# A transformer layer for eight batches: value tile 1 behind the projection's first chunks, and the shift of a layer norm from a mean taken apart

**Trace summary.** How to read it: one execution, slowest core, us unless ns; L and a number is a source line. 1 busy time by engine, 2 the same in 40 slices (tenths; PEclk the granted TensorE clock), 3 DMA queues, 4 the chain that set the end, 5 groups by cost and what they waited for, 6 DMA issues and landing times. The chain is left out here.

```text
span 1229.8 us, 24353 instructions
## 1 busy us (share of the span) xinstructions
PE 1137.4 (92%) x9076; PEld 619.2 (50%) x9076; DVE 961.0 (78%) x2734; ACT 748.3 (61%) x1398; POOL 607.8 (49%) x715
## 2 busy tenths in 40 slices
PE   6867789999999999999999999999999999986997
PEld 4424444555455554555445554555545554554443
DVE  4887878779797888779887887878887897878534
ACT  5658745676376754776476754666466754577380
POOL 2151515961389315971379414991269612882261
PEclk9978799999999999999999999999999999998999
DMA  9451240122411331212401332213401222002100
GB/s 350 104 171 30 60 118 1 36 61 62 120 23 22 82 102 52 37 42 72 129 9 30 70 105 67 37 31 83 129 6 32 61 70 77 2 11 48 40 10 35
DMA packets 110330, 80.75 MB, mean 66 GB/s; under 512 B 69537, under 2 KB 95105, under 8 KB 109059
## 3 DMA queue, kind: packets, MB, share of 16 engines
q1 hardware_dynamic: 110211, 79.19, 24.7%
HBM read 29.63 MB, written 8.39 MB: 31 GB/s over the span
## 5 line engine op out<-in xcount | busy, mean ns | idle before, releaser
L1616 POOL TENSOR_TENSOR rstd<-veps,mhalf 128x1 f32<-128x1 f32 (+1 forms) x104 | 60.9, 585 | 416.0 <-DVE veps L1303 292.2
L526 PE MATMUL gen<-x2T,t1T 128*128 128x512 f16 x1024 | 240.1, 379 | 3.3 <-ACT x2T L845 1.8
L925 ACT ACTIVATE probs<-score 128x512 f16<-128x512 f32 x360 | 189.7, 527 | 87.8 <-PE score L617 87.8
L1102 DVE TENSOR_TENSOR probs<-score,probs 128x512 f16<-128x512 f32 x360 | 199.5, 595 | 38.6 <-ACT score L927 38.2
L574 PE MATMUL down<-t2T,hT 128*128 128x512 f16 x960 | 218.7, 379 | 0.0
L927 ACT ACTIVATE score<-score 128x512 f32<-128x512 f32 x360 | 192.4, 535 | 0.0
L526 PE MATMUL gen<-xT,wa 128*128 128x512 f16 x672 | 159.1, 388 | 4.2 <-DVE mx L1225 3.7
L526 PEld LDWEIGHTS gen<-x2T,t1T 128*128 128x128 f16 x1024 | 95.5, 97 | 107.2 <-ACT x2T L845 4.4
L1225 DVE CUSTOM_DVE_ANT_0 score<-score,mask_rows 128x512 f32<-128x512 f32 (+3 forms) x312 | 143.2, 522 | 0.0
L574 PEld LDWEIGHTS down<-t2T,hT 128*128 128x128 f16 x960 | 89.7, 98 | 97.0
L1652 POOL TENSOR_TENSOR acc<-acc,acc_add 128x512 f32<-128x512 f32 x105 | 133.2, 1269 | 8.2
(11 more groups left out here) (187 smaller groups left out, 1780.9 us busy)
## 6 DMA issues: line engine op xcount, KB each, us to landing
qk<-qkn SPq DMA_DIRECT2D x360, 64.0 KB, 2.0
xo<-x SPq DMA_DIRECT2D x8, 1024.0 KB, 5.6
out<-xn SPq DMA_DIRECT2D x31, 256.0 KB, 2.3
hT<-x SPq DMA_DIRECT2D x7, 1024.0 KB, 6.5
hT<-w_fc SPq DMA_DIRECT2D x4, 1024.0 KB, 16.2
hT<-w_down SPq DMA_DIRECT2D x4, 1024.0 KB, 4.9
t2T<-w_qk SPq DMA_DIRECT2D x4, 512.0 KB, 8.1
probs<-w_v SPq DMA_DIRECT2D x1, 1024.0 KB, 11.0
```

Source lines behind the costliest of these rows:

```text
L526: mm = nc.tensor.matmul(bank[:, :], a, b, start=(start and n == 0), stop=(stop and n == len(pairs) - 1))
L925: nc.scalar.activation(probs[:, h % 2, HI, 512 * i:512 * i + n], bank[:, 0:n], ACT.Exp, scale=1.0 / S_UP)
L1102: return V.tensor_tensor(out, whole, hi, ALU.subtract)
```

**Old kernel.**

- time, median of 3 runs: 1231.47 us (1228.82 to 1231.59)
- time of the profiled execution: 1231.59 us
- its span: 1229.8 us
- TensorE matmul busy: 1137.4 us (92%)
- VectorE busy: 961.0 us (78%)
- ScalarE busy: 748.3 us (61%)
- GpSimd busy: 607.8 us (49%)
- mean granted TensorE clock: 0.977
- second operation of GpSimd's power (`shift<-mv,rstd`, 128 times): 33.1 us, mean 264 ns

**Computes.**

```python
def _layernorm(x, axis=-1, eps=1e-05):
    m = jnp.mean(x, axis=axis, keepdims=True)
    v = jnp.var(x, axis=axis, keepdims=True)
    return (x - m) / jnp.sqrt(v + eps)

...
    # attention
    qkv = x @ w_attn + b_attn
    ...
    attn = jax.nn.softmax(scores, axis=-1) * E ** (-0.5)
    o = jnp.einsum('bhts,bhsd->bhtd', attn, v)
    o = o.transpose(0, 2, 1, 3).reshape(B, T, E)
    return o @ w_proj + b_proj
...
    # feed-forward; bitlinear has a layer norm of its own ahead of the product
    h = bitlinear(x, w_fc)
    h = jax.nn.gelu(h, approximate=False)
    return bitlinear(h, w_proj)
...
    x = x + _layernorm(_L0_attn_ref(_layernorm(x, axis=-1), ...), axis=-1)
    x = x + _layernorm(_L0_ffn_ref(_layernorm(x, axis=-1), ...), axis=-1)
```

**Modification.** At the end of an iteration TensorE multiplies value tile 1 after the first three chunks of the projection of tiles 0 and 1, not before them. ScalarE takes the last feed-forward tile's normalisation (`final(3)`) before its copy of value tile 1, not after it. In every set of statistics VectorE computes the negative mean from `bn_stats` itself, in one operation ahead of `bn_aggr`; GpSimd multiplies it with `rstd` in one `tensor_tensor`, where it had one `tensor_scalar` for each tile (four where all four tiles of the input are normalised together).

```diff
--- before.py
+++ after.py
@@ -202,6 +202,7 @@
         bn = sb("bn", [PARTS, 4, TB, 6], f32)
         mv = sb("mv", [PARTS, 4, TB, 2], f32)
         veps = sb("veps", [PARTS, 4, TB], f32)
+        negm = sb("negm", [PARTS, 4, TB], f32)
         rstd = sb("rstd", [PARTS, 4, TB], f32)
         shift = sb("shift", [PARTS, 4, TB], f32)
         h_negm = sb("h_negm", [PARTS, TB], f32)
@@ -813,10 +814,10 @@
                         ffn_down(*pieces[0])
 
                 if here:
+                    project(0, 0, EC - 1)
+                    project(1, 0, EC - 1)
                     if nxt:
                         values(1)
-                    project(0, 0, EC - 1)
-                    project(1, 0, EC - 1)
                     project(0, EC - 1, EC)
                     project(1, EC - 1, EC)
                     project(2, 0, EC)
@@ -1074,9 +1075,10 @@
                     outputs_high(EC - 1)
                     if nxt:
                         values(0)
-                        values(1)
                     if prev and nxt:
                         final(3)
+                    if nxt:
+                        values(1)
                     normalise2(0)
                     normalise2(1)
                     x2_turned(0)
@@ -1240,6 +1242,8 @@
 
                 def moments(ln, tb):
 
+                    V.tensor_scalar(negm[:, ln, tb:tb + 1], bn[:, ln, tb, 1:2], bn[:, ln, tb, 4:5], -0.5,
+                                    ALU.add, ALU.mult)
                     V.bn_aggr(mv[:, ln, tb, :], bn[:, ln, tb, :]).then_inc(mv_done[ln], 1)
 
                 def terms(ln, tbs, *var_ops):
@@ -1616,10 +1620,8 @@
                     P.tensor_tensor(rstd[:, ln, tbs], veps[:, ln, tbs], mhalf[:, 0:width], ALU.pow
                                     ).then_inc(ln_pow[ln], 1)
                     pool.wait_ge(ln_pow[ln], n)
-                    for tb in range(tbs.start, tbs.stop):
-                        op = P.tensor_scalar(shift[:, ln, tb:tb + 1], mv[:, ln, tb, 0:1], rstd[:, ln, tb:tb + 1], -1.0,
-                                             ALU.mult, ALU.mult)
-                    op.then_inc(ln_shift if ln == LF else ln_ready[ln], 1)
+                    P.tensor_tensor(shift[:, ln, tbs], negm[:, ln, tbs], rstd[:, ln, tbs], ALU.mult
+                                    ).then_inc(ln_shift if ln == LF else ln_ready[ln], 1)
                     if ln == LF:
                         pool.wait_ge(ln_shift, n)
                         P.tensor_tensor(shift[:, LF, tbs], shift[:, LF, tbs],
```

**Estimate beforehand.** TensorE was taken to wait at batch ends for VectorE's chain: 0.75 + 0.5 - 0.1, about 1.1 us at seven ends, 7.7 us. Less 0.8 at the start and a little elsewhere: 6.5 us more, 1238.0 us, range 1232.0 to 1242.0.

**Effect.** Change in run time: +0.98%.

The changed kernel takes 1241.95 us (1239.49 to 1243.93), against 1230.65 us for the kernel before in the same series. The ratio of the two kernels' runs is 1.0098, with a 95% interval of 1.0083 to 1.0113; by the two medians alone it would be 1.0092. The profiled execution took 1239.58 us, with a span of 1237.9 us.

What follows compares the result with a forecast made beforehand.

Steps and rivals of the forecast that it cites:

- What bounds an iteration's end: At each batch's end TensorE waits for a chain through VectorE: statistics, GpSimd's power, ScalarE's normalisation, first turn (weight load idle 0.31 us).
- The low half of value tile 1 moves onto that chain: At each of seven batch ends VectorE takes this low half ahead of the first statistics, which start about 0.75 us later.
- The size of the added operation: Each statistic's extra VectorE operation takes 0.07 us to the next; seven ahead of value tile 3's low half, up to 0.5 us.
- 0.1 for GpSimd: At each batch end GpSimd's second operation falls from 0.264 to about 0.189 us, giving back some 0.1 us.
- The step that failed: Added VectorE operations were charged only at batch ends, seven ahead of value tile 3's low half, up to 0.5 us each end.
- The gain at the start: When the first batch is normalised, four GpSimd operations become one, which gives back about 0.8 us once.
- The way to the other side: First projected rows end earlier, GpSimd's shorter step counts everywhere: some 0.6 us less per batch, about 1227 us; faster by over 0.3%: 0.08.

**Why the direction was right and the size too small.**

The change made the kernel 0.98% slower (interval 0.83 to 1.13%), from 1230.65 to 1241.95 us; 1238.0 us had been predicted, with a range of 1232.0 to 1242.0: 6.5 us more than the 1231.47 us known then. On these 1231.47 us the ratio of 1.0098 is 12.1 us more, 1243.5 us, past the range. The main cause is the negative mean that VectorE now computes ahead of every `bn_aggr`: put into the kernel before by itself it made an iteration 1.44 us longer and the kernel 0.96% slower. The new order by itself made an iteration 0.60 us longer and the kernel 0.28% slower. The whole change made it 2.02 us longer: 1.31 at the iteration's end, counted from the last weighing (the last products of probabilities and values) to the first score product of the next iteration, and 0.72 in the rest. From the first batch's last weighing to the end, the two profiled executions differ by 12.6 us: five iterations of about 2.03, 0.73 in the first one, 1.31 in the last before the final batch, and 0.4 behind it.

- **What bounds an iteration's end: right.** The prediction had TensorE wait there for VectorE's chain of statistics. The first turn's weight load was idle 0.31 us before and 1.01 us after, and value tile 3 waited 0.62 and 1.19 us for a low half.
- **The low half of value tile 1 moves onto that chain: right, slightly too large.** The prediction gave it 0.75 us at seven ends (its own terms, 1.3 + 0.1 - 0.7, make 0.70). The trace shows the statistics 0.60 us later, and nothing lost at the end of the first batch: TensorE has 16 more products there, and this end took 24.81 us in both kernels.
- **The size of the added operation: too small.** The prediction took 0.07 us, the distance from a variance term to the next operation. The added operation holds the next one for 0.13 us, because its second column is a per-partition operand: with that column left out and a constant in its place the distance was 0.07 us, and so it was behind another operation that adds and multiplies by constants. Seven of them make 0.91 us, of which 0.69 appeared between the first statistics and the low half that releases value tile 3 (9.60 us before, 10.29 after). The prediction had 0.5 less 0.1 for GpSimd. So all the ends together came out near the 7.7 us predicted (six of 1.31 us are 7.9), but by luck: the low half cost less than forecast, the added operations more, and there were six such ends, not seven.
- **The step that failed: where the added operation costs.** The prediction counted seven added operations at each batch's end and put nothing for the others. Four statistics of the next input stand in the first steps of the up projection, and there, too, TensorE waits for VectorE: 0.72 us more in each of six iterations, 4.3 us in all, about as much as the seven operations at the ends (0.69 us at each of six). With the input's statistics put back into their old form, the rest of an iteration, from its first score product to its last weighing, went back to 117.99 us, from 118.71 (118.00 before). The row to see it by was at hand: in these steps VectorE goes from operation to operation for some 13 us without idle time, and TensorE waits twice for its maxima (0.17 and 0.30 us). The first of these waits grew to 0.42 us.
- **Half of that step is a collision that no sum of durations has.** The variance term of the input took 0.80 us instead of 0.17 and ended with GpSimd's running operation. Before it had begun 0.01 us ahead of that operation; four added operations made it 0.49 us later. Written as four operations of one column, it didn't wait (0.34 us for all four), and the rest of an iteration fell by 0.38 of its added 0.72 us; the other 0.34 us are VectorE's longer work itself. A negative mean written as the sum of two tensors met the same wait, 0.38 to 0.70 us at 26 of 128 places, each time up to the end of a running GpSimd operation; written with a per-partition operand it never did (0.21 or 0.22 us at all 128, of which 32 lay within a GpSimd operation). The Trainium skill, "SBUF — State Buffer", section "SBUF: two separate sides", has VectorE and GpSimd share one pair of ports: a VectorE operation in a mode that uses both its ports, or one with two inputs in SBUF against a GpSimd operation that reads SBUF, and the GpSimd operation exclude one another for a whole instruction, and whichever starts first has it. The sum of two tensors agrees with this by those 26 places; that the variance term of four columns ran in such a mode is not shown here, only that it waited (0.80 us).
- **The gain at the start: not seen.** The prediction took off 0.8 us for GpSimd's shorter step when the first batch is normalised. That step did fall, from 0.97 to 0.20 us, but TensorE's first turns began at 14.80 us, and at 14.77 before: TensorE had products of its own to do until then. The start of the first batch's last weighing lies between 165.4 and 169.9 us over the eight traces, whether the step is in its old form or its new one, so a gain of that size can't be read from it.
- **The way to the other side: not taken.** This was the way in which the first projected rows end earlier and the kernel gets faster. TensorE has the same work ahead of them in either order, and with the new order alone the statistics came 0.6 us later, not earlier.

The times of the runs carry this less sharply than the traces. With the variance term split, an iteration was 0.37 us shorter but the runs were not (1244.09 us, 1239.67 to 1244.25): the preparation of the weights and the last batches differ by several us between executions, and in these stretches the granted clock was below 1.00 for part of the time (a mean of 0.88 and 0.92 in the trace of that kernel, 1.00 in between). So the sums above are made from the iterations in the middle, which repeat within 0.1 us in every trace. The three of those four runs that have no trace are not accounted for.

**What to carry to other kernels.**

A busy share of 78% says nothing of the stretches in which an engine goes back to back: look for every stretch in which the bottleneck engine already waits for it, and price an added operation in all of them. Moving work from an engine off the path (GpSimd lost 11.9 us) to one on it (VectorE gained 7.9) made this kernel slower, though there was less of it. And a small operation's duration is worth less than its distance to the next one, which depends on its operands and on what GpSimd is doing at the time.

**What the runs showed of the hardware that had not been expected.**

- A VectorE `tensor_scalar` of one column held the next operation for 0.07 us with constants, and for 0.13 us with a per-partition operand.
- A VectorE `tensor_scalar` of four columns from SBUF to SBUF took 0.17 us when GpSimd was between operations, and 0.80 or 1.06 us when it came 0.49 or 0.23 us after the start of a GpSimd operation of 1.27 us; both times it ended with that operation. Four `tensor_scalar` of one column ran within such an operation in 0.34 us, without waiting, and one with a per-partition operand kept its 0.21 us in all 32 cases.
- A VectorE `tensor_tensor` of one column with two inputs in SBUF took 0.16 us at 102 places, and 0.38 to 0.70 us at 26, each time up to the end of a running GpSimd operation.
